# Attention outputs kept in raw form in DRAM, and a new order of score blocks and tiles of maxima

**Trace summary.** The page is one execution under the profiler, slowest core; times in us unless marked ns, Lnnn a source line. Parts: engine busy times, 40 slices in busy tenths (PEclk is TensorE's granted clock), DMA queues, the critical chain, the costliest instruction groups (busy, mean ns, idle before and its releaser), DMA issues. The chain is left out here.

```text
span 2474.4 us, 56285 instructions
## 1 busy us (share of the span) xinstructions
PE 2231.2 (90%) x16851; PEld 1208.6 (49%) x16852; DVE 1568.0 (63%) x2931; ACT 1368.2 (55%) x2707; POOL 486.4 (20%) x644
## 2 busy tenths in 40 slices
PE   6565999999985999999999999999999999999997
PEld 5224999999971233433434333343343343443335
DVE  6522222222215998897897987988889789788604
ACT  1241111111110377786786776777778677678772
POOL 1372222232224002102022020120220211204000
PEclk9787999999995699998998998999999999999989
DMA  8693111111112001101001011010110110101002
GB/s 314 106 124 66 34 38 34 38 34 38 35 29 64 1 14 34 32 17 28 25 23 35 15 34 28 16 33 21 28 34 15 33 29 20 30 21 34 2 1 68
DMA packets 74412, 100.47 MB, mean 41 GB/s; under 512 B 16266, under 2 KB 54936, under 8 KB 73976
## 3 DMA queue, kind: packets, MB, share of 16 engines
q1 hardware_dynamic: 59880, 71.29, 11.6%
q0 software_dynamic: 10064, 21.94, 3.3%
q10 hardware_dynamic: 4224, 4.19, 0.5%
HBM read 70.70 MB, written 26.15 MB: 39 GB/s over the span
## 5 line engine op out<-in xcount | busy, mean ns | idle before, releaser
L1081 DVE TENSOR_REDUCE mxp<-psM 128x1 f32<-128x512 f32 (+2 forms) x2304 | 1316.4, 636 | 267.0 <-PE psM L1213 153.1
L1152 ACT ACTIVATE probs<-psS 128x512 f32<-128x512 f32 (+1 forms) x2192 | 1133.6, 592 | 326.4 <-PE psS L1233 304.4
L1233 PE MATMUL psS<-qa,ka 50*128 50x512 f16 (+3 forms) x2304 | 700.4, 374 | 45.4 <-ACT probs L1152 35.7
L1213 PE MATMUL psM<-ka,qa 48*128 48x512 f16 (+2 forms) x2304 | 677.8, 381 | 70.0 <-DMA ka<-qk_scratch 35.1
L1255 PE MATMUL psO<-probs,vh 128*32 128x512 f32 (+2 forms) x5056 | 598.6, 554 | 16.5 <-ACT attn L1165 15.6
L1213 PEld LDWEIGHTS psM<-ka,qa 48*128 48x128 f16 x2304 | 178.0, 94 | 589.1 <-DVE mxp L1081 452.8
L1233 PEld LDWEIGHTS psS<-qa,ka 50*128 50x128 f16 x2304 | 186.1, 94 | 208.4 <-ACT probs L1152 184.1
L822 PEld LDWEIGHTS psH<-xgT,w_now 128*128 128x128 f32 x2272 | 266.2, 193 | 3.6
L822 PE MATMUL psH<-xgT,w_now 128*128 128x128 f32 x2272 | 266.4, 276 | 0.0
L759 DVE COPY xgT<-psX 128x256 f32<-128x256 f32 x71 | 30.1, 424 | 351.2 <-PE psX L810 351.2
L1065 POOL COPY vh<-v_all 128x544 f32 x14 | 9.4, 669 | 1101.7 <-PE psO L1255 1101.7
(11 more groups left out here) (145 smaller groups left out, 1363.9 us busy)
## 6 DMA issues: line engine op xcount, KB each, us to landing
w_sb<-w SPq DMA_DIRECT2D x16, 1024.0 KB, 10.0
y_scratch<-wv SPq DMA_DIRECT2D x71, 128.0 KB, 1.7
qa<-qk_scratch SPq DMA_DIRECT2D x116, 64.0 KB
ka<-qk_scratch SPq DMA_DIRECT2D x116, 64.0 KB
w_sb<-x SPq DMA_DIRECT2D x8, 512.0 KB, 4.9
xn_scratch<-w_sb ACTq DMA_DIRECT2D x8, 512.0 KB, 5.2
qk_scratch<-s_st SPq DMA_DIRECT2D x16, 256.0 KB, 11.4
qk_scratch<-work SPq DMA_DIRECT2D x16, 256.0 KB, 10.2
```

What stands on the lines that cost most here:

```text
L1081: dve.tensor_reduce(mxp[:, i, c:c + 1], psM[:, slot, 0:tile_width(tile)], AX, ALU.max).then_inc(m_done, 1)
L1152: act.activation(probs[u % 2][:, m, 0:w], psS[:, n % RING, 0:w], ACT.Exp).then_inc(exp_done, 1)
L1213: ins = pe.matmul(psM[:, slot, 0:w], qa[jg][rows, i * P:(i + 1) * P], ka[jg][rows, c * CH:c * CH + w], start=True, stop=not diagonal, tile ...
L1233: ins = pe.matmul(out_at[:, col:col + w], ka[j][rows, kb * P:(kb + 1) * P], qa[j][rows, (qt + 1) * CH - w:(qt + 1) * CH], start=True, stop ...
```

**Starting point.**

| | us |
|---|---|
| median of three | 2469.16 (2467.42 to 2477.64) |
| profiled execution | 2476.07, span 2474.4 |
| busy over the span: PE, DVE, ACT, POOL | 2231.2 (90%), 1568.0 (63%), 1368.2 (55%), 486.4 (20%) |
| maxima (L1081), all shapes, 1000 to 2360 us | 1128.5 |
| its four shapes, 512, 384, 256, 128 columns | 993.8, 59.6, 44.7, 30.4 |
| exponentials (L1152), both shapes, 1000 to 2360 us | 984.3 |
| DVE's first instruction of the output stage | 2421.57 |

**Task.**

```python
qkv = xn @ c_attn_w + c_attn_b            # xn: [4096, 256]
scores = einsum('bhqd,bhkd->bhqk', q, k) / sqrt(16)
attn = softmax(where(causal, scores, min))
scaled = attn * mult; scaled = scaled / sum(scaled)     # heads 0, 1, 2
out = einsum('bhqk,bhkd->bhqd', attn, v).reshape(B, S, 256)
x = x + (out @ c_proj_w + c_proj_b) + moe(xn)
```

**Patch.** The turn is gone, and so are attn, the folding matrix and the second scalar copy. ScalarE copies psO to one of two oT, which SyncE stores to o_dram, 32 x 4 rows a head. GpSimd adds groups 1, 2 and 3 to group 0 in DRAM, one after the other, with accumulating DMAs. In the last head SyncE loads the sums in transposed form (num), the denominators go to DVE for a reciprocal and through DRAM to rden, and the output stage multiplies num by rden and projects pairs of blocks of 128 rows without transposes. The early half of the last head is summed, and its denominators turned, in the output stage. In each quarter of a quad, the score block is now issued ahead of the tiles of maxima, and of four tiles one, two, none and one go with the quarters, in place of one each.

```diff
+                TILE_SHARE = (0, 1, 3, 3, 4)
...
                     def o_copy(h, u):
-                        q = NCH * h + NCH - 1 - QUADS[u][0]
+                        qt = QUADS[u][0]
                         act.wait_ge(pv_done, START + NQ * h + u + 1 + CREDIT)
-                        act.wait_ge(o_turned, START + q)
-                        act.copy(oT[:], psO[:]).then_inc(o_copied, 1)
-                    def o_keep(h, u):
...
+                        act.wait_ge(o_stored[qt % 2], START + 16 * (NCH // 2 * h + (NCH - 1 - qt) // 2))
+                        act.copy(oT[qt % 2][:], psO[:]).then_inc(o_copied, 1)
...
+                    def store(h, u):
+                        qt = QUADS[u][0]
+                        wait_apart(sp, "sp", o_copied, START + NCH * h + NCH - qt)
+                        sp.dma_start(o_dram[bass.ds(h, 1), :, qt * CH:(qt + 1) * CH].rearrange("h p s -> (h p) s"),
+                                     oT[qt % 2][:]).then_inc(o_stored[qt % 2], 16)
...
+        def sum_groups(pool, o_stored, o_summed, h, tiles, cols):
+            for q in range(2):
+                wait_apart(pool, "pool", o_stored[q], START + 16 * (NCH // 2 * h + tiles))
+            for g in (1, 2, 3):
+                for first, end in ((0, HD), (HD, VW)):
+                    pool.dma_start(o_dram[...first:end, cols], o_dram[...32 * g + first:32 * g + end, cols],
+                                   accum_op=ALU.add, max_dma_last_dim=SUM_BYTES).then_inc(o_summed, 16)
+                wait_apart(pool, "pool", o_summed, ...)
...
                         if b == 0:
-                            pe.wait_ge(o_kept, START + NCH * h + NCH - 1 - qt)
+                            pe.wait_ge(o_copied, START + NCH * h + NCH - 1 - qt)
...
-                    def turn(h, u):
-                        pe.wait_ge(o_copied, START + NCH * h + NCH - QUADS[u][0])
-                        for b in range(4):
-                            ins = pe.matmul(psO[:, 32 * b:32 * b + 32], oT[:, b * P:(b + 1) * P], con("fold"), start=True, stop=True)
-                        ins.then_inc(o_turned, 1)
...
                             for n in range(4):
-                                for t, of_next in tiles[n * len(tiles) // 4:(n + 1) * len(tiles) // 4]:
-                                    tile(...)
                                 scores(h, j, u, n)
-                                if n == 1 and before_last and ends_tile(before_last[2]):
-                                    turn(before_last[0], before_last[2])
                                 if n == PRODUCTS_AT[u] and last:
                                     products(*last)
+                                for t, of_next in tiles[TILE_SHARE[n] * len(tiles) // 4:TILE_SHARE[n + 1] * len(tiles) // 4]:
+                                    tile(...)
...
+                    for n, (c, p) in enumerate(PAIRS_OUT):
+                        pe.wait_ge(normed, START + NCH - c)
+                        for b in range(2):
+                            at = (4 * c + 2 * p + b) * P
+                            for k in range(KD):
+                                ins = pe.matmul(psP[:, n % 4, b * D:(b + 1) * D], num[:, k, at:at + P], wp[:, k, :],
+                                                start=(k == 0), stop=(k == KD - 1))
+                        ins.then_inc(projected, 1)
```

More of the change, by code:

```diff
@@ L176, in build @@
         y_dram = nc.dram_tensor("y_scratch", [NB * P, D], F32, kind="Internal").ap()
+        rden_dram = nc.dram_tensor("rden_scratch", [H, S], F32, kind="Internal").ap()
+        o_dram = nc.dram_tensor("o_scratch", [H, P, S], F32, kind="Internal").ap()
         cst = sb("cst", [P, CW])
@@ L205, in build @@
         expert_of = sb("expert_of", [P, NB], I32)
-        passed = {name: sem(f"passed_{name}") for name in ("sp", "pool", "dve")}
+        passed = {name: sem(f"passed_{name}") for name in ("sp", "pool", "dve", "act")}
         def wait_apart(eng, name, semaphore, value):
@@ L859, in _, with stage_attend @@
                     second(NB - 1, NI, 0)
-        def stage_attend(attn, side):
+        def stage_attend(num, rden, den_last, side, o_stored, o_summed, raw_loaded):
             scope = ExitStack()
@@ L868, in stage_attend @@
                 probs = [sb(f"probs{j}", [P, 4, CH], scope=scope) for j in range(2)]
-                oT = sb("oT", [P, CH], scope=scope)
+                oT = [sb(f"oT{q}", [P, CH], scope=scope) for q in range(2)]
                 mxp = sb("mxp", [P, NT, NCH], scope=scope)
@@ L881, in stage_attend @@
                 s_ready, exp_done, pv_done = sem("s_ready"), sem("exp_done"), sem("pv_done")
-                o_copied, o_turned, o_kept = sem("o_copied"), sem("o_turned"), sem("o_kept")
+                o_copied = sem("o_copied")
                 m_ready, m_done, m_chain = sem("m_ready"), sem("m_done"), sem("m_chain")
                 negm_copied, negm_loaded = sem("negm_copied"), sem("negm_loaded")
+                den_loaded, den_turned, rden_stored = sem("den_loaded"), sem("den_turned"), sem("rden_stored")
+                den_rows = sb("den_rows", [NCH * (H - 1), CH], scope=scope)
                 yg = [sb(f"yg{k}", [P, D], scope=scope) for k in range(TOPK)]
@@ L1001, in _ @@
                     negm(0, 0, late=True)
+                    def store(h, u):
[3 more added lines that the diff above has]
+                                     oT[qt % 2][:]).then_inc(o_stored[qt % 2], 16)
                     def step(h, j, i, last=False):
-                        for part in range(4):
-                            if part == 0:
+                        for u in range(NQ):
+                            qt, b = QUADS[u]
+                            if u == TURN_EARLY + 1:
@@ L1006, in step @@
                                 negm(j, 2 * h + 1, late=False)
-                            if part == 2 and not (isinstance(h, int) and h == H - 1):
+                            if u == TURN_LATE and not (last and h == H - 1):
                                 negm(1 - j, 2 * h + 2, late=True)
[L1009 to L1013, removed]
+                            if qt % 2 == 0 and b == qt and not last:
+                                wait_apart(sp, "sp", pv_done, START + NQ * h + u + 1 + CREDIT)
+                                load(h + 2, j, slice(qt * CH, (qt + 2) * CH), loaded[j])
@@ new lines, in step, with outputs_of @@
+                            if ends_tile(u):
+                                store(h, u)
+                            if last and h == H - 1:
+                                outputs_of(u)
+                    def outputs_of(u):
+                        if u == 8:
+                            sp.wait_ge(v_ready, START + H)
+                            wait_apart(sp, "sp", o_summed, SUMS * (H - 1))
+                            sp.dma_start(den_rows[0:NCH * (H - 1), :], o_dram[0:H - 1, HD, :].rearrange("h (c s) -> h c s", c=NCH)).then_inc(den_loaded, 16)
+                        if u == 11:
+                            sp.wait_ge(den_turned, START + 1)
+                            sp.dma_start(rden_dram[0:H - 1, :].rearrange("h (c s) -> h c s", c=NCH), den_rows[0:NCH * (H - 1), :]).then_inc(rden_stored, 16)
+                        if u == 13:
+                            sp.wait_ge(rden_stored, START + 16)
+                        if 15 <= u < 15 + 2 * NCH and u % 2 == 1:
+                            c = NCH - 1 - (u - 15) // 2
+                            load_num(sp, num, 0, H - 1, slice(c * CH, (c + 1) * CH), raw_loaded)
+                            load_rden(sp, rden, 0, H - 1, slice(c * CH, (c + 1) * CH), raw_loaded)
+                        if u == 30:
+                            wait_apart(sp, "sp", o_summed, SUMS * H)
+                            last_den(sp, den_last, 0, den_loaded)
+                            load_num(sp, num, H - 1, H, slice(S // 2, S), raw_loaded)
+                        if u == 33:
+                            sp.wait_ge(den_turned, START + 2)
+                            last_rden(sp, den_last, 0, rden_stored)
+                        if u == 34:
+                            sp.wait_ge(rden_stored, START + 32)
+                            load_rden(sp, rden, H - 1, H, slice(S // 2, S), raw_loaded)
@@ L1065, in step @@
                             pool.tensor_copy(vh[j][:, :, 0:VW], v_all[:, bass.ds(h + 2, 1)].rearrange("p h b d -> p (h b) d")).then_inc(v_ready, 1)
+                        side_sum(2 * h + 1)
+                        if last and h == H - 1:
+                            sum_groups(pool, o_stored, o_summed, h, 2, slice(S // 2, S))
+                        else:
+                            sum_groups(pool, o_stored, o_summed, h, 4, slice(0, S))
                     heads(pool, step)
@@ L1140, in _ @@
                     passes(dve, step)
+                    dve.wait_ge(den_loaded, START + 16)
+                    dve.reciprocal(den_rows[0:NCH * (H - 1), :], den_rows[0:NCH * (H - 1), :]).then_inc(den_turned, 1)
```

(148 more changed lines are left out.)

6 lines of the change are left out of this document (1 added, 5 removed).

**Effect.** Run time went down by 3.7%.

The changed kernel takes 2376.47 us (median, 2375.45 to 2382.05), the kernel before in the same comparison 2468.29 us. The ratio is 0.9625 with a 95% interval of 0.9596 to 0.9655: 92 us less, inside the forecast range. The profiled spans are 2374.0 and 2474.4 us; the profiled execution of before was one of its slower ones, so the spans differ by 100 us.

A forecast was written before the change was run, and what follows sets the result against it. In attention the matrix engine sets the pace, the vector engine close behind; where turns fall, the queue of maxima takes over. 2469 - 100 (turns) - 15 (output) is about 2354 us, range 2295 to 2425.

The forecast's parts named there:

- the turn as the main gain: Attention: removing 128 turns frees about 159 us of the in-order queue, of which about 100 us come back.
- The size of a turn: Per turn on the in-order queue, between 0.54 and 1.24 us come back, about 0.8 us: 100 us.
- stores in DRAM stay off the path: Stores and sums, a few megabytes a head, find memory queues about a tenth busy, so should cost nothing.
- 15 us saved in the output: Output stage, 52.8 us before: no transposes, but a store, three DRAM additions and four more transfers; some 15 us saved.
- The order of issue counted as nothing: The new place of the score blocks in the quads was counted as nothing.
- The feared 0.25 us per quad for bunched tiles: Rival in attention: tiles starve VectorE 0.25 us in 576 quads, 144 us; with slow DRAM additions about 2500 us; slower 0.08.

**Why the prediction was right, and where it was wrong.**

**The main cause.** The change is faster because TensorE no longer adds and turns the four groups of each query tile. With these multiplications left out of the kernel before, and the reciprocal of the denominators made a copy, the time fell from 2465.65 to 2358.81 us, 107 us, of which the reciprocal accounts for about 3 (3.35 us before, 0.61 as a copy). With only the new order of issue the time stayed at 2465.61 us. The prediction named the turn as the main gain, and that held.

**The size of a turn.** It said that of 1.24 us on the in-order queue (1.08 us of multiplications, 0.16 us of wait) some 0.8 us would come back, 100 us over 128 turns, because the maxima on VectorE follow close behind. The stretch of 25 quads within a head, with five turns, fell from 64.20 to 60.26 us with the turn left out, and to 60.14 in the changed kernel: 0.79 us a turn. The reason given is only half shown. VectorE's work in it stayed at 57.6 to 57.9 us, so it went from 90% to about 96% busy; but the time fell by just the 3.94 us that TensorE's own busy time fell, so the other 0.3 us of a turn went into multiplications that overlap less, and no run shows which.

**The step that failed: stores in DRAM stay off the path.** The prediction saw memory queues a tenth busy and counted the stores as free. The busy share of the memory engines was not the question. At the start of a head SyncE issues four transfers of maxima and eight loads, one by one, from 1570.50 to 1579.3 us, and the store of a buffer that was full at 1572.35 us comes behind them, at 1579.60. With two buffers, ScalarE's next copy to it then waited 4.03 us, TensorE 3.41 us behind it, and TensorE then went on at a lower granted clock (a mean of 0.90, where 1.00 is full, over the 34.14 us across the start of that head, with eight records of products in 1.93 us in place of 1.06). With four buffers in place of two the same stretch took 28.65 us at a clock of 1.00, and the time fell from 2376.5 to 2342.4 us: the wait had cost 34 us, a quarter of what the kernel could gain. The Trainium skill, page DMA: Bandwidth & Descriptors, section Issuing engines are not separate DMA queues, says that the time to initiate a DMA is usually small beside the DMA itself. The trace agrees for one issue, 0.35 to 0.72 us for each of the eight loads where the store took about 4.2 us to land; but twelve issues stood ahead of the store, and together they took about 9 us.

**The step that failed at the end: 15 us saved in the output.** From the last products to the end the kernel before took 55.8 us (2418.6 to 2474.4) and the changed kernel 56.6 (2317.4 to 2374.0). TensorE's work there did fall, from 40.2 to 31.6 us. The changed kernel's chain at the end, start, us, what:

```profile
2330.10 1.23 DVE v_all L1441
2331.34 0.04 issue
2331.38 15.68 PE psP L1469 x64
2347.06 0.02 issue
2347.09 0.69 DVE res L1451
2347.78 0.17 DVE den_last L1456
2347.95 0.02 issue
2347.97 2.15 DMA rden_scratch<-den_last
2350.12 0.02 issue
2350.14 3.23 DMA rden<-rden_scratch
...
2353.46 1.24 DVE v_all L1441
2354.70 0.04 issue
2354.74 15.95 PE psP L1469 x64
```

Two things took the saving. About 13 us pass from the last products (2316.92 to 2317.98 us) to the first projection at 2331.38. In them stand the third addition in DRAM for the later half of the tokens, the load of the denominators that waits for it, and their reciprocal and way through DRAM:

```profile
2318.32 1.64 POOL L1360 DMA_DIRECT2D o_scratch<-o_scratch  x2 [4.88 <-DMA o_scratch<-o_scratch]
...
2322.36 0.36 SPq L1386 DMA_DIRECT2D den_last<-o_scratch  x1
...
2326.25 0.56 SPq L1380 DMA_DIRECT2D rden<-rden_scratch  x1
```

ScalarE waits 9.27 us for a buffer at the same time, but that wait is not what holds the projection: with four buffers it is gone, and TensorE still stands 10.0 us, with the load of the denominators again 4.3 us behind the third addition. Between the two halves TensorE waits another 7.7 us for one reciprocal and two transfers of the denominators. The additions of the second half are not on this chain: the loads behind the last of them are issued at 2344.39, before the reciprocal's turn in VectorE's program. So sums in DRAM did reach the path, though only for about 4 us.

Ahead of the last products the last head takes 66.6 us where it took 77.2, which gives the 10 us of that part of the trace. About 5 of them are the turns: the copies of psO of the first two query tiles lie 17.13 us apart before and 16.47 after, 0.66 us for each of the seven turns in this part. The rest goes with the granted clock, 0.89 before and 1.00 after; the profiled executions of the five kernels without the turn took from 66.6 to 73.5 us there, at clocks from 1.00 to 0.86.

**The order of issue counted as nothing.** In the kernel before it changed nothing in the time (ratio 0.9984, 0.9960 to 1.0009), but by a balance: the stretch within a head fell from 64.2 to between 63.7 and 63.8 us, and the mean granted clock over the execution fell from about 0.945 to between 0.933 and 0.939. In the changed kernel the old order, put back, costs 25 us (2401.6 against 2376.5), with four buffers 11 us, within the intervals. Executions at a like clock differ by 8 to 17 us in all three comparisons, an estimate from single times; why the clock differs between the orders no run shows. The feared 0.25 us per quad for bunched tiles did not come: without the turn, the stretch within a head takes 60.1 us with the tiles bunched and 60.3 without.

So the total came out near by luck, as errors of opposite sign offset each other in part. Step by step from the kernel before: without the turn, 107 us less (2465.65 to 2358.81), where 100 were counted; with the stores, the sums and the new output stage on four buffers, 5 less (2353.44), within the intervals, where 15 were counted; with the new order, 11 less (2342.42), where nothing was counted; and with two buffers, 34 more (2376.47), where nothing was counted.

**What to carry to other kernels.**

A buffer that is emptied by a DMA has to last until that DMA has landed, and its wait begins with whatever the issuing engine has to issue ahead of it: look at the order of that engine's program, not at the busy share of the memory. When work is taken from the engine that sets the pace, read the stretches apart: here those within a head gave all that was hoped for, while those across the starts of heads gave part of it back to a wait that was new. A few us of idle TensorE cost more than themselves when the clock behind them is lower: 3.41 us of standing went with 5.5 us in the stretch around it (34.14 against 28.65 us). And a ratio near 1 does not show that an edit does nothing: look at the granted clock beside the time.

**What was not expected of the hardware.**

Once per pass of the loop over pairs of heads TensorE stands still although nothing in the trace is waited for. In the changed kernel (start, us, engine, line, operation, idle before):

```profile
1487.52 0.38 PE L1275 MATMUL psS<-qa,ka 50*128 50x512 f16 x1 [3.45 <-issue]
...
1488.69 1.94 PE L1297 MATMUL psO<-probs,vh 128*32 128x512 f32 x8
```

The gap lies where the loop begins again, and the clock falls behind it as it does behind the wait for the store: the eight records of products take 1.94 us where they take 1.06 at full clock. It stands in every kernel here, six times, 17 to 21 us in all. With four buffers the stretches across the start of a head (11 quads) alternate between 28.6 and about 33 us, and in the kernel before between about 31 or 33 and 35 to 40 us. What the engine does in the gap no run shows. The Trainium skill, page TensorE: Matmul & The Clock Gate, section HAM oscillation — how this bites in real kernels, tells of a TensorE that returns to its lower clock over waits for DMA. This trace agrees, with 0.90 in the stretch with the wait for the store and 1.00 in the same stretch with four buffers, 34.14 and 28.65 us.
